# Down products of six chunks in three rounded passes, a 128-row recurrence product, and a split last block

## The edit

- Six of the 14 chunks (places 1, 3, 5, 7, 9, 11 of the order) have their down product in three passes on rounded operands of 512 columns. ScalarE makes the chunk's high part, VectorE (places 1, 5, 9) or GpSimd (3, 7, 11) its low part. These weights are split in the fill, from a late transfer of their own.
- The other eight down products are one float32 product of 512 columns each, with the down weights as the weights. The sum therefore comes out transposed: ScalarE copies it, TensorE transposes it back in four pieces, and ScalarE copies it again.
- The recurrence's output product takes 128 rows, the 96 added ones being zeros, instead of 32.
- In the last block, ScalarE normalises one half of X's output and VectorE the other; VectorE adds the residual in halves, and each half is stored by itself.
- x has 12 places instead of 16; a block from the 13th on is loaded when the store of the block that lay there has ended.
- The written orders of all engines are new, in the fill, the steady step and the drain, and the gate's weights are loaded later in the fill.

```diff
+SPLIT = (1, 3, 5, 7, 9, 11)
+LOW_DVE = (1, 5, 9)
+LOW_POOL = (3, 7, 11)
...
-        wc_sb = sb("wc_sb", [NS, D])
+        wc_sb = sb("wc_sb", [P, D])
...
-        lam, bu, hs = sb("lam", [NS, TB]), sb("bu", [NS, TB]), sb("hs", [NS, 2, TB])
+        lam, bu, hs = sb("lam", [NS, TB]), sb("bu", [NS, TB]), sb("hs", [P, 2, TB])
...
+        def x_hi_act(act, b, k):
...
+            act.activation(gh[0:m, :], gc[0:m, k % 3, :], ACT.Copy).then_inc(x_hi, 1)
+
+        def x_low(eng, b, k, done):
...
+            eng.tensor_tensor(gl[0:m, :], gc[0:m, k % 3, :], gh[0:m, :].bitcast(F32), ALU.subtract).then_inc(done, 1)
...
         def x_down_pe(pe, b, k):
...
-            for i in range(TPB):
-                ins = pe.matmul(banks[4][:, i * P:(i + 1) * P], src[:, i * P:(i + 1) * P], wd_sb[0:m, j, :],
-                                start=(k == 0 and i == 0), stop=True, skip_group_check=True)
-            ins.then_inc(x_d, 1)
+            if k in SPLIT:
...
+                pe.matmul(banks[4][:, :], wd_lo[0:m, c], gh[0:m, :], start=False, stop=True, skip_group_check=True)
+                pe.matmul(banks[4][:, :], wd_hi[0:m, c], gl[0:m, :], start=False, stop=True, skip_group_check=True)
+                pe.matmul(banks[4][:, :], wd_hi[0:m, c], gh[0:m, :], start=False, stop=True,
+                          skip_group_check=True).then_inc(x_d, 1)
+            else:
+                x_gated(pe, b, k)
+                pe.matmul(banks[4][:, :], wd_sb[0:m, w - NSP, :], gc[0:m, k % 3, :],
+                          start=(k == 0), stop=True, skip_group_check=True).then_inc(x_d, 1)
+            emptied[4] = ((x_yt, b + 1),)
+
+        def x_turn_pe(pe, b):
+            after(pe, x_yt, b + 1)
+            bank_pe(pe, 4)
             for i in range(TPB):
+                ins = pe.transpose(banks[4][:, i * P:(i + 1) * P], yx[:, i * P:(i + 1) * P], ident)
+            ins.then_inc(x_t, 1)
...
+        def x_yt_act(act, b):
             act.wait_ge(x_d, NJ * (b + 1))
             after(act, X.tmp, b)
+            after(act, X.ybn, b)
+            act.activation(yx[:, :], banks[4][:, :], ACT.Copy).then_inc(x_yt, 1)
+
+        def x_y_act(act, b):
+            act.wait_ge(x_t, b + 1)
             act.activation(yx[:, :], banks[4][:, :], ACT.Copy).then_inc(x_y, 1)
...
+        def x_last_dve(dve):
...
+            for i in range(TPB // 2, TPB):
+                ins = dve.tensor_scalar(tmpx[:, i * P:(i + 1) * P], yx[:, i * P:(i + 1) * P], nx.r[:, par, 1, i:i + 1],
+                                        nx.r[:, par, 2, i:i + 1], ALU.mult, ALU.add)
...
+            dve.tensor_tensor(own(b)[:, HT:TB], own(b)[:, HT:TB], tmpx[:, HT:TB], ALU.add).then_inc(x_last, 1)
...
+            dve.tensor_tensor(own(b)[:, 0:HT], own(b)[:, 0:HT], tmpx[:, 0:HT], ALU.add).then_inc(x_last, 1)
```

More of the change, by code:

```diff
@@ L32 @@
 LAST = HF - (NJ - 1) * P
+XR = 12
+SPLIT = (1, 3, 5, 7, 9, 11)
+LOW_DVE = (1, 5, 9)
+LOW_POOL = (3, 7, 11)
+NSP = len(SPLIT)
 LN_EPS = 1e-5
@@ L239, in apply @@
             after(act, ph.xa, b)
-            for i in range(TPB):
+            for i in range(TPB // 2 if ph is X and b == NB - 1 else TPB):
                 ins = act.activation(dst[:, i * P:(i + 1) * P], y[:, i * P:(i + 1) * P], ACT.Identity,
@@ L248, in add_residual @@
         def add_residual(pool, ph, b, src):
+            if ph is X and b == NB - 1:
+                return
             pool.wait_ge(ph.tmp, b + 1)
             pool.nop().then_inc(p_seen, 1)
-            pool.tensor_tensor(blk(xres, b), blk(xres, b), src[:, :], ALU.add).then_inc(ph.xa, 1)
+            pool.tensor_tensor(own(b), own(b), src[:, :], ALU.add).then_inc(ph.xa, 1)
         wqkv_sb = sb("wqkv_sb", [P, 3 * D])
@@ L914, in x_hidden_pe, with x_gated @@
             emptied[u] = ((x_gu, n + 1),)
+        place = {j: n for n, j in enumerate([ORDER[k] for k in SPLIT] + [ORDER[k] for k in range(NJ) if k not in SPLIT])}
+        gh, gl = sb("gh", [P, TB], F32R), sb("gl", [P, TB], F32R)
+        x_hi, x_lov, x_lop = sem("x_hi"), sem("x_lov"), sem("x_lop")
+        x_yt, x_t = sem("x_yt"), sem("x_t")
+        def x_gated(eng, b, k):
+            j = ORDER[k]
+            if j < JE:
+                after(eng, x_gc, JE * b + j + 1)
+            else:
+                after(eng, x_gu, NJ * b + k + 1)
@@ new lines, in x_parted, with x_freed @@
+        def x_parted(eng, b, k):
+            if k in LOW_DVE:
+                after(eng, x_lov, len(LOW_DVE) * b + LOW_DVE.index(k) + 1)
+            else:
+                after(eng, x_lop, len(LOW_POOL) * b + LOW_POOL.index(k) + 1)
+        def x_freed(eng, b, k):
+            s = SPLIT.index(k)
+            after(eng, x_d, NJ * b + SPLIT[s - 1] + 1 if s else NJ * (b - 1) + SPLIT[-1] + 1)
+        def x_hi_act(act, b, k):
+            m = rows(ORDER[k])
+            x_gated(act, b, k)
+            x_freed(act, b, k)
+            act.activation(gh[0:m, :], gc[0:m, k % 3, :], ACT.Copy).then_inc(x_hi, 1)
@@ L916, in x_down_pe, with x_lo_dve, x_lo_pool @@
+        def x_low(eng, b, k, done):
+            m = rows(ORDER[k])
+            after(eng, x_hi, NSP * b + SPLIT.index(k) + 1)
+            x_freed(eng, b, k)
+            eng.tensor_tensor(gl[0:m, :], gc[0:m, k % 3, :], gh[0:m, :].bitcast(F32), ALU.subtract).then_inc(done, 1)
+        def x_lo_dve(dve, b, k):
+            x_low(dve, b, k, x_lov)
+        def x_lo_pool(pool, b, k):
+            x_low(pool, b, k, x_lop)
         def x_down_pe(pe, b, k):
             j = ORDER[k]
+            m, w = rows(j), place[j]
@@ L1044, in store @@
             def store(b):
+                if b == NB - 1:
+                    for h in (1, 0):
+                        c = slice(h * HT, (h + 1) * HT)
+                        sp.wait_ge(x_last, 3 - h)
+                        sp.dma_start(blk(out, b)[:, c], own(b)[:, c]).then_inc(s_out, 16)
+                    return
                 sp.wait_ge(X.xa, b + 1)
-                sp.dma_start(blk(out, b), blk(xres, b)).then_inc(s_out, 16)
+                if b > 0:
+                    sp.wait_ge(s_out, 16 * b)
+                sp.dma_start(blk(out, b), own(b)).then_inc(s_out, 16)
             def fill():
                 load_next(1)
+                load_next(2)
                 a_swap_sp(sp, 0, 0)
-                load_gate()
                 a_swap_sp(sp, 0, 1)
-                load_next(2)
                 a_swap_sp(sp, 1, 0)
-                a_swap_sp(sp, 1, 1)
                 load_next(3)
                 load_next(4)
+                a_swap_sp(sp, 1, 1)
+                load_gate()
+                a_swap_sp(sp, 2, 0)
                 load_next(5)
-                a_swap_sp(sp, 2, 0)
-                load_up()
[L1061 to L1066, removed]
+                a_swap_sp(sp, 2, 1)
+                a_swap_sp(sp, 3, 0)
+                load_down()
+                a_swap_sp(sp, 3, 1)
+                load_next(6)
+                load_up()
                 a_swap_sp(sp, 4, 0)
                 a_swap_sp(sp, 4, 1)
+                load_next(7)
                 a_swap_sp(sp, 5, 0)
+                load_split()
                 a_swap_sp(sp, 5, 1)
             def steady(i):
+                if has(i + 6):
+                    a_swap_sp(sp, i + 6, 0)
+                    a_swap_sp(sp, i + 6, 1)
                 if has(i - 2):
@@ L1133, in fill @@
                 root(pool, Bp.ymv, Bp.yrs, nyb.m, nyb.r, nyb.n, 2, 4 * LN_EPS)
+                split_down_pool(pool)
                 root(pool, Bp.mv, Bp.rs, nb.m, nb.r, nb.n, 3)
+                add_residual(pool, Bp, 2, tmpb)
+                add_residual(pool, C, 1, tmpc)
+                root(pool, C.mv, C.rs, ncx.m, ncx.r, ncx.n, 2)
+                root(pool, A.mv, A.rs, na.m, na.r, na.n, 6)
+                root(pool, R.mv, R.rs, nr.m, nr.r, nr.n, 1)
+                c_skip_pool(pool, 2)
             def steady(i):
                 if has(i - 1):
[L1138 to L1160, removed]
                     root(pool, X.ymv, X.yrs, nx.m, nx.r, nx.n, i - 1)
+                if has(i):
+                    x_chunk_pool(pool, i, 3)
                 if has(i + 4):
@@ L1164, in steady @@
                 if has(i):
[L1165 to L1168, removed]
+                    x_lo_pool(pool, i, 3)
                     x_chunk_pool(pool, i, 4)
@@ L1173, in steady @@
                     x_chunk_pool(pool, i, 5)
+                if has(i + 4):
+                    root(pool, Bp.mv, Bp.rs, nb.m, nb.r, nb.n, i + 4)
+                if has(i + 2):
+                    root(pool, C.ymv, C.yrs, nyc.m, nyc.r, nyc.n, i + 2)
+                if has(i):
+                    x_chunk_pool(pool, i, 6)
+                    x_chunk_pool(pool, i, 7)
+                if has(i + 3):
+                    root(pool, Bp.ymv, Bp.yrs, nyb.m, nyb.r, nyb.n, i + 3, 4 * LN_EPS)
+                if has(i):
+                    x_lo_pool(pool, i, 7)
+                    x_chunk_pool(pool, i, 8)
+                    x_chunk_pool(pool, i, 9)
+                    x_chunk_pool(pool, i, 10)
```

(213 more changed lines are left out.)

721 lines of the change are left out of this document (355 added, 366 removed).

## The computation

```python
# C, per sequence, 32 states
lam = sigmoid(u @ Wl.T + bl); Bu = u @ Wb.T
h_t = lam_t * h_(t-1) + Bu_t
y   = H @ Wc.T + u * Dp
# X
combine = scatter(top2(softmax(x @ gate_w.T)) / sum * 2.5)
g = silu(x @ w_gate[e]) * (x @ w_up[e])                # 8 experts of 176 columns
y = sum_e combine[e] * (g @ w_down[e])
y = y + (silu(x @ sw_gate) * (x @ sw_up)) @ sw_down    # shared, 352 columns
```

## Baseline

| what | value |
| --- | --- |
| time, median of 3 runs | 904.15 us (902.96 to 904.67) |
| the profiled execution's own time | 899.18 us |
| its span | 897.3 us |
| mean granted TensorE clock | 0.987 |
| PE busy, 0 to 150 us | 101.8 us |
| PE busy, 150 to 850 us | 699.5 us |
| busy share of the span | PE 94%, DVE 68%, ACT 66%, POOL 62% |
| chain of waits, share of PE | 87% |

### One profiled run, no edit

How to read it: one execution, slowest core, us unless ns; L and a number is a source line. 1 busy time by engine, 2 the same in 40 slices (tenths; PEclk the granted TensorE clock), 3 DMA queues, 4 the chain that set the end, 5 groups by cost and what they waited for, 6 DMA issues and landing times.

```text
span 897.3 us, 20225 instructions
## 1 busy us (share of the span) xinstructions
PE 839.0 (94%) x7172; PEld 672.6 (75%) x7172; DVE 608.4 (68%) x1983; ACT 591.6 (66%) x1243; POOL 558.7 (62%) x777
## 2 busy tenths in 40 slices
PE   4766678999999999999999999999999999999995
PEld 3434446878878787887878787887878788888885
DVE  3376887778686868868686877858585958555342
ACT  3558778666776776777776776677676756646432
POOL 2226664856758395756849385675839495755654
PEclk9999998999999999999999999999999999999998
DMA  5131000000000000001000000000000000000000
GB/s 178 60 106 49 24 16 22 13 25 13 14 25 26 25 20 18 24 14 36 13 25 25 25 13 14 24 14 12 26 12 2 13 13 1 1 14 1 13 13 24
DMA packets 12741, 22.57 MB, mean 25 GB/s; under 512 B 2624, under 2 KB 3552, under 8 KB 12640
## 3 DMA queue, kind: packets, MB, share of 16 engines
q1 hardware_dynamic: 12640, 21.27, 7.0%
HBM read 8.68 MB, written 4.19 MB: 14 GB/s over the span
## 4 chain that ended last, share of the span: by engine, by line
PE 87%; ACT 3%; DVE 3%; POOL 3%; issue 2%; DMA 1%; POOLq 0%; SPq 0%; ACTq 0%; DVEq 0%
PE bank L929 23%; PE bank L906 6%; PE bank L913 6%; PE bank L907 6%; PE bank L908 6%; PE bank L912 6%; PE bank L911 6%; PE bank L231 3%; PE bank L314 3%; PE bank L339 2%; PE bank L381 2%; PE bank L394 2%; PE bank L719 2%; PE bank L342 2%; PE bank L384 2%
## 5 line engine op out<-in xcount | busy, mean ns | idle before, releaser
L973 POOL TENSOR_TENSOR wstage<-gu,cw 128x512 f32<-128x512 f32 x176 | 224.6, 1285 | 52.7 <-DVE gu L961 33.4
L946 ACT ACTIVATE sil<-bank 128x512 f32<-128x512 f32 (+1 forms) x224 | 133.4, 596 | 162.5 <-PE bank L908 141.7
L961 DVE TENSOR_TENSOR gu<-bank,sil 128x512 f32<-128x512 f32 x176 | 119.8, 685 | 165.6 <-PE bank L913 76.7
L929 PE MATMUL bank<-wd_sb,wstage 128*128 128x128 f32 (+1 forms) x1792 | 228.0, 276 | 0.2 <-POOL wstage L973 0.2
L929 PEld LDWEIGHTS bank<-wd_sb,wstage 128*128 128x128 f32 (+1 forms) x1792 | 217.0, 191 | 10.4 <-issue 2.6
L906 PE MATMUL bank<-xh,wg_lo 128*128 128x512 f32 (+1 forms) x224 | 109.1, 487 | 0.3 <-DVE wstage L961 0.3
L913 PE MATMUL bank<-xh,wu_hi 128*128 128x512 f32 (+1 forms) x224 | 88.6, 396 | 0.0
L908 PE MATMUL bank<-xh,wg_hi 128*128 128x512 f32 (+1 forms) x224 | 88.5, 395 | 0.0
L911 PE MATMUL bank<-xh,wu_lo 128*128 128x512 f32 (+1 forms) x224 | 88.4, 395 | 0.0
L907 PE MATMUL bank<-xl,wg_hi 128*128 128x512 f32 (+1 forms) x224 | 88.4, 395 | 0.0
L912 PE MATMUL bank<-xl,wu_hi 128*128 128x512 f32 (+1 forms) x224 | 88.3, 394 | 0.0
(11 more groups left out here) (190 smaller groups left out, 1890.9 us busy)
## 6 DMA issues: line engine op xcount, KB each, us to landing
xres<-x SPq DMA_DIRECT2D x16, 256.0 KB, 2.9
swapped<-k_lin SPq DMA_DIRECT2D x32, 128.0 KB, 2.0
swapped<-q_lin SPq DMA_DIRECT2D x32, 128.0 KB, 2.0
out<-xres SPq DMA_DIRECT2D x16, 256.0 KB, 2.0
cst<-consts SPq DMA_DIRECT2D x2, 512.0 KB, 5.9
wd_sb<-wd SPq DMA_DIRECT2D x1, 896.0 KB, 6.9
wstage<-wg SPq DMA_DIRECT2D x1, 880.0 KB, 5.3
wstage<-wu SPq DMA_DIRECT2D x1, 880.0 KB, 6.5
```

What stands on the lines that cost most here:

```text
L929: ins = pe.matmul(banks[4][:, i * P:(i + 1) * P], src[:, i * P:(i + 1) * P], wd_sb[0:m, j, :], start=(k == 0 and i == 0), stop=True, skip_ ...
L946: act.activation(sil[0:m, k % 2, :], banks[gate_bank(k)][0:m, :], ACT.Silu).then_inc(x_sil, 1)
L961: dve.tensor_tensor(dst, banks[up_bank(k)][0:m, :], sil[0:m, k % 2, :], ALU.mult).then_inc(x_gu, 1)
L973: pool.tensor_tensor(gc[:, k % 3, :], gu[:, j % 2, :], cw[:, par, :], ALU.mult).then_inc(x_gc, 1)
```

## Measured

The edit hardly moved the run time (+0.41%).

The changed kernel takes 904.56 us (median of 20 runs, 901.79 to 907.19), beside 900.52 us (20 runs) for the kernel before in the same comparison: a ratio of 1.0041, with a 95% interval of 1.0028 to 1.0054. The forecast was 884 us; it is 0.4% slower instead.

A forecast was written before the change was run, and what follows sets the result against it. TensorE, busy in every slice from about 160 us on, was taken as the bound. Saving 17 us over 16 blocks, 3 us in the fill and nothing net at the end, 904 less 20 gives 884 us, range 873 to 894 us.

The forecast's parts named there:

- TensorE's sum: Work over 16 blocks: split chunks save 18 us, others 2.5, recurrence 3, transposes cost 7; 17 us saved.
- the forecast's terms for them: Down products over 16 blocks: six split chunks save 18 us, eight others 2.5 us, four transposes per block cost 7 us.
- That what is given to the other engines costs nothing while TensorE doesn't wait for them: From about 160 us on: work moved off TensorE comes off the time, at no cost unless TensorE must wait.
- a way to the other side: Split chunks' buffers and accumulation bank: TensorE waits 1.5 us per block, 24 us return, about 908 us; slower had chance 0.05.
- The fill, 3 us shorter by its new order: Start of kernel, TensorE idle a third of the time: new order closes some of it, 3 us, with little behind it.
- The drain: Part from block 12 on: the per-block saving was counted there too, 4.3 us.
- The end, nothing net: End of kernel: new transposition and second copy, over a microsecond, offset by dividing normalisation, residual and store; nothing net.

## Afterwards

### Why the prediction was wrong

The forecast was 884 us, 20 us less; the kernel became 4 us slower, 904.56 against 900.52 us. Of the 24 us between the two, 8.7 us are missing in the twelve steps (12.8 us were counted on, 4.1 us came), 6.0 us in the drain (4.3 us were counted on, it became 1.7 us longer) and some 9.4 us in the fill (3 us were counted on, it became some 6.4 us longer).

The main cause is that TensorE waits for low parts that GpSimd can't make in time: these waits are 11.2 us in all, most of them for one chunk, that of place 7. With that single low part made by VectorE instead, and nothing else changed, the kernel took 895.81 us, 0.6% less than the kernel before, where the change as it stands is 0.4% slower. The second cause is the longer fill.

- *TensorE's sum, 17 us over 16 blocks or 1.07 us per step.* Right. A step of the kernel before took 51.31 us with no wait in it; of the changed kernel's 51.03 us, 1.00 us is waiting, so the work fell by 1.28 us. The three passes of a split chunk take 0.70 us and a 512-column float32 product 0.86 us, both as forecast. With the old down products in the new kernel a step had 0.87 us more work, about what the forecast's terms for them give (18 and 2.5 less 7 us, over 16 blocks 0.84 us each). The recurrence's product fell to 0.81 us, and with the old down products behind it to 0.89 us, as assumed.
- *That what is given to the other engines costs nothing while TensorE doesn't wait for them.* This is the step that failed: the forecast gave no reason why the condition should hold. GpSimd was busy for 62% of the span before, but its work came in stretches of up to 18.6 us without a gap, and the new low parts, 1.28 us each, fell into such a stretch. In nine of the twelve steps TensorE waits 0.84 us for the low part of place 7 and 0.16 us for the exponentials of the attention's keys; over the 12 steps the waits take back some 11 of the 15 us that the work saved (12 times 1.28), and the steps gave 4.1 us. The forecast had a way to the other side by waits of 1.5 us per block, ending at 908 us, with a chance of 1 in 20: that TensorE could wait for a split chunk was seen, and its chance was what was mis-sized. It looked for the wait at the single pair of buffers and at the accumulation bank. The wait came from the order of GpSimd's list: the high part was ready 2.3 us before GpSimd took up the low part, and for the transposed sum TensorE waited only once, for 0.69 us in the last block. That the time came near 908 us is partly luck, as the longer fill is in it.
- *The fill, 3 us shorter by its new order.* Wrong in sign. The first expert product came at 155.4 us instead of 145.4. Two things do it. The new order: put back, with the old down products in place, it brought 899.43 us down to 894.98 us; with the new ones it brought 904.56 us down to 902.29 us. And the split of the down weights: with the old order in both, the kernel that has it starts its steady part at 150.6 us, the one without at 145.3 us; 2.2 us of that come with the split's own place in GpSimd's list, the rest was not explained. Ten microseconds overstate the loss, as one of the two profiled executions lies below its median and the other above; from the medians' 4.0 us, the 4.1 us of the steps and the 1.7 us of the rest, some 6.4 us remain for the fill.
- *The drain, where the same 1.07 us per block were counted on.* They didn't come: TensorE waits 4.7 us for the other engines from block 12 on, 2.25 us of it for low parts on GpSimd, where it had waited 0.5 us, and this part is 1.7 us longer. With the old down products it was 153.3 us instead of 156.2.
- *The end, nothing net.* Right, by half a microsecond: from the end of the last down product to the end of the span it took 9.5 us before and takes 9.0 us now, with a transposition and a copy more and the halves less.

Together, with old down products in the new orders the kernel is 0.17% faster than before, and the new down products, as placed, make it 0.58% slower than that. Why the new order makes the fill longer was not taken apart by engine.

### What to carry to other kernels

A saving on the bounding engine that is paid for by others is to be checked against their lists, at the places where the new operations stand, and not against their mean busy share: an engine at 62% can still be without a gap for 18 us. When a hand-over is late by a little less than one operation, look for the engine that lies idle at that moment; moving one operation of 1.3 us per block was worth 9 us here. And one-time work put into a fill lengthens it when it stands between two links of the chain: here 1.8 us of GpSimd's time held up by 2.2 us what stood behind it.

### What the runs showed of the hardware

GpSimd's small operations get longer while VectorE works on two inputs from the on-chip memory. In a steady step of the changed kernel, the first two operations of a root on 128x4 elements take 0.56 and 0.62 us and the third 1.45 us (from 439.04 us on), next to three VectorE operations of that kind from 438.44 to 440.83 us; the same three in another root of that step, from 434.53 on, take 0.23, 0.23 and 1.04 us. Over the whole trace of the changed kernel, the first operation of a root took 0.56 us or more in all 35 cases that overlap such a VectorE operation, and 0.25 us or less in the 93 others. The page GPSIMD Engine Reference of the Trainium skill (section Specifications) says that the two engines share interfaces to this memory and that VectorE instructions with two inputs from it contend for them; the trace agrees, with the numbers above. The root ahead of the late low part took 2.9 us, and one undisturbed 1.9 us, so the lengthening is about as large as TensorE's wait of 0.84 us; that it is the reason was not tested.

A low part of 128x512 elements takes GpSimd 1.28 us. On VectorE 24 of the 48 in the changed kernel took 0.66 to 0.70 us, and 15, among them nearly all of place 9, over 1.0 us. The same page of the Trainium skill (section Elementwise — side-by-side cycle accounting) gives a ratio of 1.96 for an addition of 2048 elements; 1.28 to 0.68 us, a ratio of 1.9, agrees, and the slower ones don't.

A float32 product with 32 rows was slower than the same one with 128 rows, 96 of them zeros: four of 128 columns took 1.08 us from start to start with 32 rows, ahead of a rounded product; with 128 rows they took 0.81 us ahead of a rounded product and 0.89 us ahead of a float32 one.

In the fill a wait of TensorE can cost more than its length, as a slower clock can follow it. In the changed kernel TensorE was busy for 6.2 of the 12 us from 94 to 106 us, at a granted clock of 1.00; from 106.1 to 119.6 us the granted clock was 0.50. Over the stretch from 100 to 150 us it was 0.83, with TensorE busy for 32.2 us of 50; in the kernel before it was 0.90, with 38.1 us busy. In the steady part it is 1.00 in both. The spread of the times goes with it: in one comparison of 20 runs of the kernel before, the four with a mean clock of 0.975 to 0.977 took 902.3 to 903.7 us, the four with 0.985 to 0.988 took 897.9 to 900.0 us. The same product, that of the projection, in the chain of the changed kernel, at full speed and at half, that is at 2.4 and at 1.2 GHz:

```profile
74.63 0.88 PE bank L325 x2
...
109.04 1.72 PE bank L325 x2
```
